# Splitting the attention output o into two halves one body earlier

**Trace summary.** The page is one execution under the profiler, slowest core; times in us unless marked ns, Lnnn a source line. Parts: engine busy times, 40 slices in busy tenths (PEclk is TensorE's granted clock), DMA queues, the critical chain, the costliest instruction groups (busy, mean ns, idle before and its releaser), DMA issues. The chain is left out here.

```text
span 1473.4 us, 31692 instructions
## 1 busy us (share of the span) xinstructions
PE 1316.5 (89%) x10041; PEld 1111.7 (75%) x10044; DVE 709.3 (48%) x1504; ACT 723.8 (49%) x1290; POOL 719.6 (49%) x570
## 2 busy tenths in 40 slices
PE   4787888999999999968799799999999999969997
PEld 2676777878788888857677678888888877848886
DVE  3666767666666666646455522222222221216666
ACT  2565757777777776755345333333333333313332
POOL 1222534444445444534357476657564764224664
PEclk8898999999999999989999999999999999989998
DMA  6700020202020202052245455445444644233443
GB/s 211 240 2 1 16 80 16 79 14 78 14 78 17 75 21 71 21 133 68 88 134 170 145 208 170 163 152 185 145 160 140 210 143 150 82 96 101 143 143 114
DMA packets 97055, 157.69 MB, mean 107 GB/s; under 512 B 7512, under 2 KB 75096, under 8 KB 96864
## 3 DMA queue, kind: packets, MB, share of 16 engines
q1 hardware_dynamic: 61584, 98.91, 20.2%
q0 software_dynamic: 11008, 33.57, 7.1%
q10 hardware_dynamic: 24400, 24.39, 5.1%
HBM read 103.85 MB, written 52.99 MB: 106 GB/s over the span
## 5 line engine op out<-in xcount | busy, mean ns | idle before, releaser
L1842 POOL TENSOR_TENSOR w_hi<-raw,nought 128x1024 fp32r<-128x1024 f32 x62 | 117.4, 1894 | 153.5 <-DMA raw<-in_rw 143.1
L708 POOL TENSOR_SCALAR_AFFINE_SELECT A<-A 128x1536 f32<-128x1536 f32 x64 | 100.7, 1573 | 143.6 <-ACT A L642 143.5
L1982 DVE TENSOR_TENSOR r_prod<-r_U,r_act_g 128x512 f32<-128x512 f32 x84 | 58.1, 692 | 233.1 <-ACT r_act_g L1940 233.1
L1897 PE MATMUL r_D<-w_down,LG 128*128 x672 | 159.2, 380 | 1.7 <-ACT LG L1954 1.7
L1940 ACT ACTIVATE r_act_g<-r_G 128x512 f32<-128x512 f32 x84 | 50.2, 597 | 214.7 <-PE r_U L91 214.7
L1844 POOL TENSOR_TENSOR w_lo<-raw,w_hi 128x1024 fp32r<-128x1024 f32 x62 | 147.4, 2378 | 4.9
L1897 PEld LDWEIGHTS r_D<-w_down,LG 128*128 128x128 f32 x672 | 121.1, 190 | 15.3 <-issue 2.4
L688 POOL TENSOR_TENSOR qz<-qT,k_sums 128x512 f32<-128x512 f32 x33 | 42.1, 1275 | 133.0 <-DVE k_sums L769 133.0
L1277 POOL DMA_INDIRECT slot_rows<-f_sw_raw,slot_i x64 | 68.9, 1076 | 65.7 <-DVE slot_i L1390 32.8
L1976 DVE TENSOR_TENSOR x_lo<-r_X,x_hi 128x256 fp32r<-128x256 f32 x84 | 35.6, 424 | 124.0 <-ACT x_hi L1931 123.9
L642 ACT ACTIVATE A<-pS 128x1536 f32<-128x1536 f32 x64 | 92.2, 1441 | 0.0
(11 more groups left out here) (277 smaller groups left out, 3929.1 us busy)
## 6 DMA issues: line engine op xcount, KB each, us to landing
raw<-in_rw SPq DMA_DIRECT2D x64, 512.0 KB, 5.5
w_down<-in_rw SPq DMA_DIRECT2D x32, 512.0 KB, 3.8
slot_rows<-X SPq DMA_DIRECT2D x24, 512.0 KB, 5.9
r_rows<-slot_rows ACTq DMA_DIRECT2D x44, 256.0 KB, 2.9
slot_results<-LG ACTq DMA_DIRECT2D x42, 256.0 KB, 2.9
X<-in_x SPq DMA_DIRECT2D x8, 1024.0 KB, 12.2
f_sw_raw<-h_rows POOLq DMA_DIRECT2D x16, 512.0 KB, 4.4
out<-s_res SPq DMA_DIRECT2D x16, 512.0 KB, 3.1
```

The lines of the kernel that those rows point to most:

```text
L708: pool.affine_select(out=a, in_=a, compare_op=ALU.is_ge, fill=0.0, base=0, pattern=[[0, 12], [1, P]], channel_multiplier=-1).then_inc(s["s ...
L1842: pool.tensor_tensor(w_hi[:, slot, w], raw[k][:, w], nought[:, :].broadcast_to([P, W3]), ALU.add).then_inc(w_lead, 1)
L1897: mm = pe.matmul(pD[:, 0:E], aT[k % 2][:, j, :], w_down[:, bass.ds(slot, 1), j * E:(j + 1) * E].rearrange("p a w -> p (a w)"), start=j == ...
```

**Timings so far.**

| | us |
|---|---|
| median of 3 runs | 1474.88 (1471.99 to 1475.6) |
| profiled execution, its own time | 1475.0 |
| its span in the profile | 1473.4 |
| TensorE matmul busy | 1316.5 (89%) |
| VectorE busy | 709.3 (48%) |
| ScalarE busy | 723.8 (49%) |
| GpSimd busy | 719.6 (49%) |

**Reference program.**

```python
mod = (silu(c) @ wmod).reshape(8, 6, 1, -1)          # sa, ca, ga, sb, cb, gb per batch
h = layernorm(x) * (1 + ca) + sa                     # x is 8 x 1024 x 256
# causal linear attention, 16 heads of 16
q, k, v = split(h @ W_qkv.T); q = elu(q) + 1; k = elu(k) + 1    # q also scaled
num = causal(q k^T) v + q S;  den = causal sums of q k
o = num / den
x = x + ga * (o @ W_out.T)
h = layernorm(x) * (1 + cb) + sb
x = x + gb * (shared_swiglu(h) + routed_swiglu(h))   # top 1 of 32 experts
```

**Change tried.**

`o_hi` and `o_lo` of tile i-1 are now made in body i, the body that makes o of that tile. On ScalarE this stands behind `den_wide` (even bodies) or `spread_q` (odd bodies) and ahead of the copy of `h2T`. On VectorE it stands behind the state `S` (even bodies, and the last one) or behind `sum_k` (odd bodies). The projection stays where it was, at tile i-2. The number and shapes of the instructions stay the same.

```diff
@@ ScalarE
+            def lead_o(b, i):
+                wait(act, "o_done", tiles(b, i))
+                wait(act, "pr_done", tiles(b, i - 2))
+                act.activation(o_hi[i % 2][:, :, :], o[i % 2][:, :, :], ACT.Copy).then_inc(s["ohi"], 1)
+
@@ ScalarE, body
-                    if not behind(2):
-                        wait(act, "o_done", tiles(b, i - 2))
-                        wait(act, "pr_done", tiles(b, i - 4))
-                        act.activation(o_hi[i % 2][:, :, :], o[i % 2][:, :, :], ACT.Copy).then_inc(s["ohi"], 1)
                     if not last:
                         if i % 2:
                             wait(act, "krow_done", pairs(b, p))
...
+                    if not behind(1):
+                        lead_o(b, i - 1)
                     if 4 <= i and not first:
                         wait(act, "ht_done", pairs(b - 1, i - 4))
@@ VectorE
+            def rest_o(b, i):
+                wait(dve, "ohi", tiles(b, i))
+                dve.tensor_tensor(o_lo[i % 2][:, :, :], o[i % 2][:, :, :], o_hi[i % 2][:, :, :], ALU.subtract).then_inc(s["olo"], 1)
+
@@ VectorE, body
-                    if not behind(2):
-                        wait(dve, "ohi", tiles(b, i - 2))
-                        dve.tensor_tensor(o_lo[i % 2][:, :, :], o[i % 2][:, :, :], o_hi[i % 2][:, :, :], ALU.subtract).then_inc(s["olo"], 1)
                     if not last:
                         wait(dve, "sc_done", tiles(b, i))
...
+                        if i % 2 == 0 or last:
+                            rest_o(b, j)
                     if i % 2 and not last:
                         sum_k(b, p + 1)
+                        rest_o(b, j)
```

**Forecast.** TensorE was taken to set the pace, with short waits for other engines. Net 9 to 12 us over six batches plus 6 us in the first two made 1474.9 - 16 = 1459 us, 8 times in 10 between 1448 and 1472.

**Outcome.** Faster: a run takes 1.6% less time than it did.

The changed kernel took 1450.65 us (1449.86 to 1454.15, 4 runs) against 1475.19 us for the kernel before on the same chip: a ratio of 0.9842, with a 95% interval of 0.9824 to 0.9861. It is 24.5 us faster, where 16 were forecast. The profiled span went from 1473.4 to 1448.3 us. The start of the first product of the last projection went from 641.2 to 616.2 us, so the gain lies in the attention part and is handed on whole to the rest.

What follows compares the result with a forecast made beforehand.

Steps and rivals of the forecast that it cites:

- The direction: Whole kernel: faster by over 0.3% with chance 0.82, within 0.3% 0.11, slower 0.07.
- the main mechanism: TensorE's 46.8 us pause before the projection: making both halves of o earlier lets the projection follow the transposes at once.
- the first two batches: They hold some 28 us of the 46.8 us pause; with VectorE loaded with statistics, a quarter is gained, 6 us.
- the later batches: Six batches: 2.4 us gained in four bodies of each, less costs; net 1.5 to 2 us each, 9 to 12 us.
- the costs: ScalarE's 0.41 us o_hi copy goes first: transposes wait about 0.4 us longer for v_pad, logits perhaps 0.3 us for h2T.
- a missing gain: Last even bodies: ScalarE's chain to den_wide binds, so an earlier projection brings nothing.
- a rival: ScalarE's mid-body o delays h2T, v_pad, den_all 0.4 us in some 40 of 64 bodies: about 1482 us; slower 0.07.

**Why the prediction was right, and where its size was off.**

The forecast was 1459 us, and the kernel took 1450.65 us against 1475.19 us before. The direction and the main mechanism held; the size was 16 us against 24.5.

**The main cause.** TensorE no longer waits for the halves of o: the pause ahead of the projection (the product of o with the output weights) sums to 1.9 us instead of 46.8 us. In the first two batches it was the low half's place in VectorE's order that made the projection late. With the high half early but the low half still at the head of VectorE's next body, the kernel took 1482.4 us, with first batches about as long as before (81.4 and 81.0 us against 81.3 and 80.5). With both halves as late as before, but the layer norm's statistics moved out of the low half's way, it took 1464.2 us, and the first two batches took 71.9 and 78.0 us. In the six later batches both halves were late: the early high half alone took the pause there from 22.5 to 14.7 us and no further.

The Trainium skill, "PSUM — Partial Sum Buffer", section "Engine vs sequencer instructions", says that the queues of ScalarE, VectorE and GpSimd are strictly first in, first out. The trace agrees: in the kernel before, one `o_hi` was ready at 89.46 us, and its `o_lo` began at 91.13 us, after the statistics ahead of it in program order.

**Right: the later batches.** The forecast was 9 to 12 us net over six batches, the projection following the transposes at once and a part being lost to ScalarE's new order. Measured from batch to batch they gave 1.7, 1.5, 1.5, 1.5 and 3.0 us, and the last one 1.7 us up to its last projection: 10.9 us. In the batch that gave 3.0 us the kernel before had a clock of 0.98 where the others had 1.00, and was 1.5 us longer than they; without that the sum is 9.4 us.

**Right in kind, off in detail: the costs.** The copy that makes `o_hi` now stands on ScalarE ahead of the copies `h2T` (for the router logits) and `v_pad` (for v). It was forecast to make transposes wait 0.4 us longer for `v_pad` and logits 0.3 us for `h2T`. In one late batch the wait for `v_pad` grew from 0.33 to 0.64 us; the logits wait 0.20 us each time, 2.8 us in 14 waits. The larger cost was one that the forecast named only as a missing gain: waits for `den_wide`, the denominators spread out for a transpose, rose from 0.2 to 6.3 us. The forecast also named a rival, that this order would cost more than it gives, at about 1482 us. The kernel with the low half left late took 1482.4 us, but the match is mostly chance: about 2 us of that lay ahead of the first batch's projection weights and 2.0 us in a last batch at a lower clock, and the rival's own terms (16 us more than 1474.9, less a third of a gain of 16) give about 1486.

**Wrong in size: the first two batches.** The prediction gave them 28 us of the pause, as the rest of the 46.8, and took a quarter, 6 us, since VectorE is loaded with statistics there. Both numbers were off. The trace of the kernel before has 24.2 us in them, as the later batches hold 22.5; and they gave 14.3 us (8.1 and 6.2), of which 10.8 are fewer pauses and 3.4 less busy time of TensorE. The step that failed was to read VectorE's load as a limit on three quarters of the pause. VectorE was busy in some 13 of 20 us; most of the harm was the order, with 1.4 us of statistics ahead of a 0.4 us subtraction that TensorE needed at once. In odd bodies the 1.70 us pause went altogether. In part the load did bind: 11.4 us came back as waits for VectorE's mask of the scores, now the work behind the statistics. Ahead of that mask TensorE waited 0.54 us in even bodies where the projection had waited 0.62, and 5.19 us at the switch from the first batch to the second in place of 5.59.

**Missing from the sum: the clock.** The forecast had no term for it. The attention part became 25 us shorter and its pauses 19.9 us fewer; the other 5 us are busy time of the same products. In the first two batches TensorE's busy time fell from 135.7 to 132.2 us, at granted clocks of 0.93 and 0.98 instead of 0.91 and 0.94. In the seventh batch it fell from 67.5 to 65.9 us, at 1.00 instead of 0.98. The first part goes with the pauses. In the kernel before, TensorE dropped to 1.2 GHz behind two of its five 1.70 us pauses. One pair of bodies took 19.1 us at a granted clock of 0.91 behind such a drop, where the same work with the same pauses took 17.6 us at 1.00. With the high half alone early, and these pauses kept, it again dropped behind two of the five, one of them at another place. With the pauses gone, shortened to 0.39 us by moving the statistics, or filled with six or twelve idle products, it did not drop there at all. The low-clock stretches behind the long pauses at the switches of the batches stayed in all of them.

The seventh batch's part is not shown to belong to the change: a batch of 72.9 us at 0.98 came in the same place with the statistics moved, and in the fifth batch with six idle products. Nor is the first part shown to be a gain that can be had alone: with six idle products in those pauses and the projection as late as before, the first two batches took only 0.7 us less together, and the kernel was 0.3% slower than before.

The Trainium skill, "TensorE: Matmul & The Clock Gate", section "HAM oscillation — how this bites in real kernels", describes a kernel in which each wait for data sends the clock to half rate, so that the work behind each wait starts slow. The trace agrees in kind, with 19.1 us instead of 17.6 behind one such pause, but three of five pauses of the same 1.70 us did not bring it.

**What to carry to other kernels.**

When a small operation stands between two engines, look at what stands ahead of it in its own engine's program order, above all in the prologue or the first rounds, where other work is often added; a mean busy share of about 65%, as VectorE had here, hides such a queue. "issue" in front of a product with several inputs means that the cause is to be looked up by hand: take the end of each producer and see which came last. Move all links of the chain together: the high half alone made this kernel slower. Sum a pause by stage before giving a stage its share of it. Where pauses of a busy TensorE are removed, its clock may give something on top, and where a run's clock differs, compare stretches at equal clock first, and look at every pause of the kind in every run before one stretch is taken as proof.

**What was not expected of the hardware.**

- The clock fell to its lower level behind two of five pauses of 1.70 us and not behind the other three: 19.1 against 17.6 us for a pair of bodies. With the high half alone early it was two of five again, one of them at another place.
- Twelve idle products in each of seven bodies ahead of the loop went with stalls of 4.6 to 5.0 us at the loop's first scores, and later batches of 78 to 80 us instead of 71.3; with half as many products it didn't come. The cause stays open.
- An idle 128x128 fp32 product showed as two records, 0.12 us apart, so that twelve took 2.84 us and not the 1.4 us that had been planned.
- In three of the edited kernels the first scores, at 43 us, took 2.09 us and not 1.15 us, and the first batch's `wo_hi` came 1.8 to 2.8 us later. With the statistics moved, the granted clock up to that copy was 0.73, where the kernel before had 0.82. Why is open, but 2 us of a total can come from that stretch.
